# An adaLN transformer block: down products a tile later, transposing pieces between them, and scores in two pairs

## The diff under test

There are five parts.

1. The fill of G, U, D, XT and PT becomes one stream: all G and U of tile t, then the first half (h = 0) of the down products of tile t-1 with the two XT of tile t+1 between its parts, then the eight PT of tile t alternating with the parts of the second half (h = 1) of tile t-1. Before, the transposes and the down products of a tile had lists of their own that went ahead of G and U.
2. A step takes up to 2.45 units of fill instead of 2.01, and a transposing piece counts 0.2 (AT 0.3) instead of 0.4 (0.5).
3. Buffers: 5 instead of 4 of x2, two of pT instead of one, 8 instead of 12 of pr, one of xq instead of two. A piece takes the PSUM bank that was given up first, instead of the next in a ring.
4. The steps of the second layernorm stand further ahead of XT.
5. In a step whose fill counts under 1.5 units the scores are issued in two pairs: the first pair waits only for the exponential eA of the step before, then comes the fill, and the second pair waits for eB.

```diff
-NX2 = 4
-NPR = 12
+NX2 = 5
+NPR = 8
...
-COST = {"O": 2.0, "G": 1.0, "U": 1.0, "D": 1.0, "AT": 0.5, "XT": 0.4, "PT": 0.4, "WS": 0.4}
+COST = {"O": 2.0, "G": 1.0, "U": 1.0, "D": 1.0, "AT": 0.3, "XT": 0.2, "PT": 0.2, "WS": 0.2}
 PARTS = {"G": 2, "U": 2, "D": 8}
+ROOM = 2.45
+LN_GAP = 12
...
-    outs, xts, post, stream = [], [], [], []
-    for t in range(NT):
-        outs += [("O", t, h) for h in range(2)]
-        xts += [("XT", t, h) for h in range(2)]
-        stream += [(kind, t, ib) for ib in range(NIB) for kind in "GU"]
-        post += [("PT", t, ib) for ib in range(NIB)] + [("D", t, h) for h in range(2)]
+    outs = [("O", t, h) for t in range(NT) for h in range(2)]
+    lead = [("XT", t, h) for t in range(0, NT, 4) for h in range(2)]
+    stream = []
+    for t in range(NT + 1):
+        if t < NT:
+            stream += [(kind, t, ib, half) for ib in range(NIB) for kind in "GU" for half in range(2)]
+        downs = [[("D", t - 1, h, part) for part in range(8)] if t else [] for h in range(2)]
+        if (t + 1) % 4 and t + 1 < NT:
+            downs[0][2:2] = [("XT", t + 1, 0)]
+            downs[0][5:5] = [("XT", t + 1, 1)]
+        stream += downs[0]
+        for q in range(8):
+            stream += [("PT", t, q)] if t < NT else []
+            stream += downs[1][q:q + 1]
...
-        if kind == "XT":
-            if key[2]:
-                return 0
-            need = [(("O", t, 1), 6)]
-            need += [(("XT", t - 1, 1), 5)] if t else []
-            need += [(("U", t - 2, NIB - 1), 3)] if t >= 2 else []
+        if kind == "XT" and key[2] == 0:
+            need = [(("O", t, 1), 8)]
+            need += [(("G", t - 1, 0), LN_GAP)] if t % 4 else []
             return latest(*need)
...
         if kind == "PT":
-            return latest((("U", t, NIB - 1), 2 + key[2] // 3))
-        if kind == "D" and key[2] == 0:
-            return latest((("PT", t, NIB - 1), 1))
+            return latest((("U", t, NIB - 1), 3 + key[2] // 3))
         return 0
...
-    lines = (turns, sums, outs, xts, post, stream)
+    lines = (turns, sums, outs, lead, stream)
...
+        if used + COST[pick[0][0]] > ROOM or (pick[0][0] in "GUD" and used + COST[pick[0][0]] > 2.45):
+            s, used = s + 1, 0.0
+            continue
         key = pick.pop(0)
...
-    ln_at = lambda t: done[("XT", t, 0)] - 4
+    ln_at = lambda t, n: done[("XT", t, 0)] - ((7, 5, 4, 2)[n] if t % 4 == 0 else (10, 8, 6, 3)[n])
...
-    xq = [at(sa, f"xq{i}", [128, D], BF16) for i in range(2)]
+    xq = at(sa, "xq", [128, D], BF16)
...
-    pT = at(sa, "pT", [128, NIC * 128], BF16)
+    pT = [at(sa, f"pT{i}", [128, NIC * 128], BF16) for i in range(2)]
...
-        def scores(s):
+        def scores(s, apart=False, between=()):
...
             if s:
-                t.wait_ge(sm("exp_b"), s)
-            k, q, ks = kk[n % 2], qq[n % 2], slice(128 * j, 128 * (j + 1))
+                t.wait_ge(sm("exp_a" if apart else "exp_b"), s)
             t.matmul(pb0[:, 0:512], k[0:32, ks], q[0:32, :], start=True, stop=True, tile_position=(0, 0))
             t.matmul(pb0[:, 512:1024], k[64:96, ks], q[64:96, :], start=True, stop=True, tile_position=(64, 0)).then_inc(sm("sc_a"), 1)
+            for key in between:
+                piece(key)
+            if apart:
+                t.wait_ge(sm("exp_b"), s)
             t.matmul(pb1[:, 0:512], k[32:64, ks], q[32:64, :], start=True, stop=True, tile_position=(32, 0))
             t.matmul(pb1[:, 512:1024], k[96:128, ks], q[96:128, :], start=True, stop=True, tile_position=(96, 0)).then_inc(sm("sc_b"), 1)
...
             if 1 <= s <= NSTEP:
                 values(s - 1)
+            todo = fill.get(s, [])
             if s + 1 < NSTEP:
+                if sum(COST[k[0]] for k in todo) < 1.5:
+                    scores(s + 1, True, todo)
+                    continue
                 scores(s + 1)
-            for key in fill.get(s, []):
+            for key in todo:
                 piece(key)
...
         def turned_x(t, h):
             v.wait_ge(sm("xt_mm"), 2 * t + h + 1)
-            if t >= 2:
-                v.wait_ge(sm("u_mm"), NIB * (t - 1))
+            if t:
+                v.wait_ge(sm("u_mm"), NIB * t)
...
-            if t and ib == 0:
-                v.wait_ge(sm("wd_mm"), 8 * t)
+            if t >= 2 and ib == 0:
+                v.wait_ge(sm("wd_mm"), 8 * (t - 1))
```

More of the change, by code:

```diff
@@ L146, in due @@
         if kind == "AT":
[L147 to L150, removed]
+            need = [(("O", t // 2 - 1, 1), 1)] if t >= NDUO and t % NDUO == 0 else []
+            d = latest(*need) if need else 0
+            return None if d is None else max(d, duo_end(t) + AT_AFTER)
         if kind == "WS":
@@ L159, in due @@
             return None if d is None else max(d, 128 * (t // 4 + 1) + O_AFTER)
-        if kind == "XT":
-            if key[2]:
-                return 0
-            need = [(("O", t, 1), 6)]
-            need += [(("XT", t - 1, 1), 5)] if t else []
-            need += [(("U", t - 2, NIB - 1), 3)] if t >= 2 else []
-            return latest(*need)
[L167 to L171, removed]
+        if kind == "XT" and key[2] == 0:
+            need = [(("O", t, 1), 8)]
+            need += [(("G", t - 1, 0), LN_GAP)] if t % 4 else []
+            return latest(*need)
+        if kind == "G" and key[2] == 0 and key[3] == 0:
+            return latest((("XT", t, 1), 1))
         if kind == "PT":
-            return latest((("U", t, NIB - 1), 2 + key[2] // 3))
-        if kind == "D" and key[2] == 0:
-            return latest((("PT", t, NIB - 1), 1))
+            return latest((("U", t, NIB - 1), 3 + key[2] // 3))
         return 0
     s, used = 0, 0.0
-    lines = (turns, sums, outs, xts, post, stream)
+    lines = (turns, sums, outs, lead, stream)
     ready = lambda line: line and due(line[0]) is not None and due(line[0]) <= s
@@ L185, in _schedule @@
             continue
+        if used + COST[pick[0][0]] > ROOM or (pick[0][0] in "GUD" and used + COST[pick[0][0]] > 2.45):
+            s, used = s + 1, 0.0
+            continue
         key = pick.pop(0)
[L187 to L193, removed]
+        fill.setdefault(s, []).append(key)
+        used += COST[key[0]]
+        done[key[:3]] = s
     return fill
@@ L333, in _emit @@
     wgt = at(sw_, "wgt", [128, 2048], BF16)
-    at(sw_, "wpad", [128, 1024], F32)
     wqn = [at(sw_, f"wqn{i}", [128, 2048], FP8) for i in range(2)]
@@ L362, in _emit @@
     bank_of, before = {}, {}
[L363 to L371, removed]
+    last, shut, nth = {}, {}, 0
+    for s in range(last_step + 1):
+        for k in fill.get(s, []):
+            key = k[:3] if k[0] in PARTS else k
+            nth += 1
+            if key not in bank_of:
+                usable = [b for b in range(2 if s < NSTEP + 2 else 8) if shut.get(b, 0) is not None]
+                b = min(usable, key=lambda b: shut.get(b, 0))
+                bank_of[key], before[key] = b, last.get(b)
+                last[b], shut[b] = key, None
+            if k[0] not in PARTS or k[3] == PARTS[k[0]] - 1:
+                shut[bank_of[key]] = nth
     def fb(key):
@@ L515, in sp_program @@
         for i in range(NX2):
-            y.wait_ge(sm(f"out_stored{i}"), 32 * NT // NX2)
+            y.wait_ge(sm(f"out_stored{i}"), 32 * len(range(i, NT, NX2)))
     def pool_program(g):
@@ L764, in scores @@
                 t.wait_ge(sm(f"qkv_in{n % 2}"), 80 * (n // 2 + 1))
+            k, q, ks = kk[n % 2], qq[n % 2], slice(128 * j, 128 * (j + 1))
             if s:
-                t.wait_ge(sm("exp_b"), s)
-            k, q, ks = kk[n % 2], qq[n % 2], slice(128 * j, 128 * (j + 1))
+                t.wait_ge(sm("exp_a" if apart else "exp_b"), s)
             t.matmul(pb0[:, 0:512], k[0:32, ks], q[0:32, :], start=True, stop=True, tile_position=(0, 0))
             t.matmul(pb0[:, 512:1024], k[64:96, ks], q[64:96, :], start=True, stop=True, tile_position=(64, 0)).then_inc(sm("sc_a"), 1)
+            for key in between:
+                piece(key)
+            if apart:
+                t.wait_ge(sm("exp_b"), s)
             t.matmul(pb1[:, 0:512], k[32:64, ks], q[32:64, :], start=True, stop=True, tile_position=(32, 0))
@@ L797, in gate_up @@
             for kc in range(4 * half, 4 * half + 4):
-                ins = t.matmul(b, xq[c % 2][:, 128 * kc:128 * (kc + 1)], w[:, INNER * kc + 512 * ib:INNER * kc + 512 * (ib + 1)],
+                ins = t.matmul(b, xq[:, 128 * kc:128 * (kc + 1)], w[:, INNER * kc + 512 * ib:INNER * kc + 512 * (ib + 1)],
                                start=(kc == 0), stop=(kc == 7))
@@ L811, in down @@
             for ic in range(4 * part, 4 * part + 4):
-                ins = t.matmul(b, pT[:, 128 * ic:128 * (ic + 1)], wds[q % NWD][:, 512 * (ic % 8):512 * (ic % 8 + 1)],
+                ins = t.matmul(b, pT[c % 2][:, 128 * ic:128 * (ic + 1)], wds[q % NWD][:, 512 * (ic % 8):512 * (ic % 8 + 1)],
                                start=(ic == 0), stop=(ic == NIC - 1))
```

(20 more changed lines are left out.)

## The computation

```python
h = _layernorm(x) * (1 + ca) + sa
x = x + ga * attn(h)               # 16 heads, each the difference of two softmaxes
h = _layernorm(x) * (1 + cb) + sb
x = x + gb * ffn(h)
...
# attn: q, k, v = h @ Wq, h @ Wk, h @ Wv, with a rotary embedding on q and k
w = probs[:, :, 0] - lam * probs[:, :, 1]        # probs = softmax(q k^T), 32 half-heads of 32
attn = rmsnorm(w @ v) * subln_g * (1.0 - LAMBDA_INIT)
return attn @ Wo
...
# ffn: weights rounded to -1, 0, 1, activations to 8 bits with one scale for each token
gate = _silu(_bitlinear(x, w_gate))              # 1024 -> 4096
up = _bitlinear(x, w_up)                         # 1024 -> 4096
return _bitlinear(gate * up, w_down)             # 4096 -> 1024
```

## The kernel as it stood

| what | before |
|---|---|
| time, median of 3 runs | 2362.02 us (2359.35 to 2363.24) |
| the profiled execution's own time; span of its slowest core | 2366.74 us; 2365.7 us |
| busy over the span: TensorE, ScalarE, VectorE | 73%, 56%, 50% |
| stretch 560 to 760 us (first quarter of the attention): TensorE, ScalarE, VectorE busy of 200 us; granted clock | 108.27, 139.87, 109.57; 0.50 |
| stretch 760 to 960 us: the same | 140.42, 127.34, 128.02; 0.74 |
| stretch 1260 to 1500 us (attention with fill): the same, of 240 us | 205.48, 164.72, 122.30; 0.92 |
| 2060 to 2366 us (tail): TensorE busy of 306 us | 223.5 |

### Profiler output for the unedited kernel

How to read it: one execution, slowest core, us unless ns; L and a number is a source line. 1 busy time by engine, 2 the same in 40 slices (tenths; PEclk the granted TensorE clock), 3 DMA queues, 4 the chain that set the end, 5 groups by cost and what they waited for, 6 DMA issues and landing times.

```text
span 2365.7 us, 42950 instructions; the slowest of 8 cores (2343.1 to 2365.7 us)
## 1 busy us (share of the span) xinstructions
PE 1729.8 (73%) x15432; PEld 905.8 (38%) x15432; DVE 1192.4 (50%) x1914; ACT 1332.9 (56%) x1398; POOL 400.7 (17%) x452
## 2 busy tenths in 40 slices
PE   2447786455555478888977888897788889767777
PEld 1113232233333334444444444444444444423333
DVE  4352687477645676355334635523463543355544
ACT  2332465667676666767766676776676677600000
POOL 3131464132323220001011000100110010010000
PEclk8778898555555588989977998998799899878888
DMA  9969987356666740432340132243103123302222
GB/s 196 180 72 155 246 268 230 107 200 202 212 205 212 231 139 24 113 86 62 112 120 27 24 113 80 68 113 109 33 29 112 58 90 113 101 1 81 76 66 73
DMA packets 114934, 280.15 MB, mean 118 GB/s; under 512 B 12840, under 2 KB 49960, under 8 KB 106280
## 3 DMA queue, kind: packets, MB, share of 16 engines
q1 hardware_dynamic: 78840, 149.46, 22.9%
q0 software_dynamic: 35888, 127.93, 20.0%
HBM read 271.00 MB, written 25.23 MB: 125 GB/s over the span
## 4 chain that ended last, share of the span: by engine, by line
PE 47%; DVE 15%; issue 14%; DMA 11%; ACT 8%; POOL 2%; SPq 1%; DVEq 1%; ACTq 0%; POOLq 0%
PE pm L798 8%; PE pb L768 7%; ACT eB L957 7%; PE pv L798 6%; PE pvz L784 6%; PE pm L812 4%; DMA wds<-wdq 4%; PE pv L812 3%; DMA qd<-qo 3%; PE pb L798 2%; DMA wmb<-wmod 2%; DVE pr L1295 1%; DMA wfp<-wd 1%; DVE pT L1304 1%; PE pb L732 1%
## 5 line engine op out<-in xcount | busy, mean ns | idle before, releaser
L955 ACT ACTIVATE eA<-pb,mneg 128x1024 bf16<-128x1024 f32 x512 | 570.0, 1113 | 505.3 <-PE pb L769 495.7
L957 ACT ACTIVATE eB<-pb,mneg 128x1024 bf16<-128x1024 f32 x512 | 566.4, 1106 | 0.0
L768 PE MATMUL pb<-qq,kk 32*128 32x512 bf16 x512 | 231.4, 452 | 258.8 <-ACT eB L957 229.6
L784 PEld LDWEIGHTS pvz<-vv,eA 128*128 128x128 bf16 x4096 | 214.8, 110 | 174.2 <-issue 105.9
L784 PE MATMUL pvz<-vv,eA 128*128 128x65 bf16 x4096 | 250.3, 212 | 31.3 <-DVE nrm L1170 29.5
L784 PE MATMUL pvz<-vv,eB 128*128 128x65 bf16 x4096 | 250.1, 212 | 0.0
L769 PE MATMUL pb<-qq,kk 32*128 32x512 bf16 x512 | 238.3, 465 | 0.0
L770 PE MATMUL pb<-qq,kk 32*128 32x512 bf16 x512 | 238.2, 465 | 0.0
L771 PE MATMUL pb<-qq,kk 32*128 32x512 bf16 x512 | 238.1, 465 | 0.0
L586 POOL TENSOR_TENSOR dif<-nrm 128x256 f32<-128x256 f32 x64 | 56.1, 876 | 1066.4 <-DVE nrm L1170 1066.4
L784 PEld LDWEIGHTS pvz<-vv,eB 128*128 128x128 bf16 x4096 | 198.3, 111 | 0.0
(11 more groups left out here) (226 smaller groups left out, 2887.2 us busy)
## 6 DMA issues: line engine op xcount, KB each, us to landing
wds<-wdq SPq DMA_DIRECT2D x128, 512.0 KB, 4.5
wfp<-wd POOLq DMA_DIRECT2D x32, 1024.0 KB, 6.8
vv<-vd SPq DMA_DIRECT2D x64, 260.0 KB, 3.6
xt<-wg POOLq DMA_DIRECT2D x16, 1024.0 KB, 9.4
xt<-wu POOLq DMA_DIRECT2D x16, 1024.0 KB, 7.2
kk<-kd SPq DMA_DIRECT2D x128, 128.0 KB, 2.7
wfp<-wg POOLq DMA_DIRECT2D x16, 1024.0 KB, 6.2
wfp<-wu POOLq DMA_DIRECT2D x16, 1024.0 KB, 5.6
```

The source lines that it names most:

```text
L768: t.matmul(pb0[:, 0:512], k[0:32, ks], q[0:32, :], start=True, stop=True, tile_position=(0, 0))
L784: ins = t.matmul(pvz[:, o:o + VW], e[:, 512 * h + 128 * c:512 * h + 128 * (c + 1)], va, start=(j == 0 and h == 0 and c == 0), stop=(j == 7 ...
L955: s_.activation(eA[s % 2][:], pb0[:], AF.Exp, scale=float(SCAL), bias=mneg[:, 2 * p:2 * p + 1]).then_inc(sm("exp_a"), 1)
L957: s_.activation(eB[s % 2][:], pb1[:], AF.Exp, scale=float(SCAL), bias=mneg[:, 2 * p + 1:2 * p + 2]).then_inc(sm("exp_b"), 1)
```

## On the chip

The kernel now needs 4.7% less time.

| | before | after |
|---|---|---|
| median of 4 runs | 2360.68 us (2358.99 to 2363.24) | 2251.31 us (2244.52 to 2298.24) |
| ratio, with its 95% interval | | 0.9526 (0.9502 to 0.9551) |
| profiled execution; span of its slowest core | 2366.74 us; 2365.7 us | 2251.85 us; 2250.8 us |
| busy: TensorE, ScalarE, VectorE | 73%, 56%, 50% | 79%, 59%, 53% |

What follows compares the result with a forecast made beforehand. It took the ScalarE-TensorE round trip to bound the first quarter, TensorE the middle's full steps, and quantization waits the tail. Gains of 35, 25 and 45 us sum to 105 off 2362: 2257 us, 8 in 10 between 2205 and 2315.

Steps and rivals of the forecast that it cites:

- First quarter: Attention steps almost without fill: score pairs cut steps from 3.0 toward 2.5 us, some 60 us; weight rounding leaves 35 us.
- 132.3 us of waits: First quarter of the attention: ScalarE standing still for the next scores, read as 116 waits over 400 us.
- Middle: Full steps stay bound by TensorE; roomier steps carry transposes, little-fill steps gain from pairs, some transpose waits go: 25 us.
- some waits: Middle: waits of transposes on VectorE, counted within the 25 us without a size of their own.
- Tail: After the attention: down products of the tile before cover quantization waits; 306 us falls to about 245, counted as 45 us.
- fear for the clock: Tail: the clock may not hold, so 45 us was counted rather than 60.
- start and end: Tail: 20 us allowed within the forecast length of about 245 us.
- The slow side: Weight rounding holds the first quarter; fewer pr buffers and VectorE's queue add tail waits: about 2380 us; slower 0.06.

## Review

### Why the prediction was right in the sum, and where its terms were off

Forecast were 2257 us and a gain of 105 us (2205 to 2315 us); 2251 us and 109 us were measured. The sum holds, but one of its three terms was little more than half of what was measured. In the sum it doesn't show, and that is luck: the other two gave less than forecast. By the medians over the eight cores the three stretches gave 29.6, 42.8 and 38.7 us for a forecast of 35, 25 and 45 us; the figures below are those of the slowest core of each execution. Below, eA and eB are the two exponentials of a step of the attention.

**The main cause.** The order of the fill, with the down products a tile late and the transposing pieces between them, takes TensorE's waits for the quantization chain out of the stream: in the tail its waits for VectorE fell from 57.0 to 17.2 us, and in the middle those for the quantized input, product and transposes from 79.6 to 27.5 us. And the roomier steps leave many steps with no fill at all, where scores in two pairs pay. Neither half does it alone. With the pairs alone on the old order the kernel gained 1.1%, with all of the change but the pairs 1.8%, with both 4.7%. With the down products put back right behind their own tile's transposes, which then stand in a bunch, and the rest of the change kept, it took 2357.41 us instead of 2251.31 us: the whole gain but 0.2%. Of these 106 us the delay is 53 and the interleaving 53 us, since with the delay kept and the pieces in a bunch the kernel took 2304.33 us. In the middle as many waits came back in another place: those for the attention's own normalization on VectorE rose from 22.7 to 78.1 us, and with the order, the room and the buffers alone the middle gained only 13.0 us.

**First quarter, forecast -35 us, measured -26 us.** The forecast was that with the first pair of scores under eB a step falls from 3.0 us toward 2.5 us, some 60 us in all, and that the arrival of weights takes part of it back. The mechanism is the right one, and both of its sizes were too small. 109 of the 128 steps took 2.29 us on average, 2.02 and 2.54 us in turn, instead of 3.02 us: 80 us. But the other 19 took 119.8 us together, and 54 us went back. There VectorE waits for weight pieces, 81.2 us in all against 48.7 us before, its normalization comes late, and TensorE waits 51.0 us for it, against 11.0 us. With the same pieces loading only a quarter of their bytes the quarter took 327.5 us instead of 369.2 us, and TensorE waited 24.0 us. (The 132.3 us of waits that the forecast read are from 560 to 960 us, some 150 us past the end of this quarter; the quarter itself had 123.3 us.)

**Middle, forecast -25 us, measured -51 us. This is the mis-sized term.** I took roomier steps, little-fill steps and "some waits" together as 25 us. Without the pairs the middle took 1244.1 us, so the rest of the change is worth 13.0 us (1257.1 us before) and the pairs, on top of it, 37.8 us; by the medians over the eight cores 8.9 and 33.9 us. The step that failed is that I didn't count the empty steps that the change makes. By the schedule, 80 of the 384 steps from 128 on have under 1.5 units of fill, against 48 before; of these 68 hold none at all, against 27. It is mostly the room that makes them: the kernel's own dealing function gives 19 empty steps with the new order and a room of 2.01 units, and 51 with the order before, the room of 2.45 and the lower count of the pieces. No kernel with only one of the two was run. With fill in the order before, the pairs gained nothing in the middle: ScalarE's eA waited 41.5 us less and its eB 43.0 us more, and all of these waits of eB come behind steps with transposing pieces between the pairs.

**Tail, forecast -45 us, measured -43 us.** The mechanism named was the right one. TensorE's waits for the quantized input (27.3 us in three rows before) fell to 7.8 us, those for the quantized product (18.5 us) to none; together 38 us, in spite of the down products of tile 11 that now stand in the tail, 15 us by the forecast. I was wrong to fear for the clock: without the gaps it rose from 0.84 to 0.92. That 45 and 43 us agree is in part luck. The sum took 1.90 us, the length of one group of eight products, for their pace; in an unbroken stream the groups start 1.73 us apart (2042.14, 2043.87 and 2045.60 us), so four tiles take 180 us and not 198. Against that TensorE still waits 33.5 us in the tail, where the forecast had 20 us for start and end. The kernel after, tail, 30 us each in the table of stretches:

```profile
2025.00:2055.00 30.00, 25.45 (x108) 11.34 (x109) 18.57 (x31) 4.13 (x6) 0.93 (x2) 0.81 0.00 1
2055.00:2085.00 30.00, 28.09 (x160) 13.80 (x158) 22.21 (x40) 2.16 (x4) 0.00 (x0) 1.00 0.48 158
2085.00:2115.00 30.00, 29.78 (x147) 13.76 (x145) 24.42 (x47) 4.73 (x7) 0.00 (x0) 1.00 0.14 39
```

With the waits gone, the clock rises from 0.81 to 1.00, its upper level (2.4 GHz); none of the 30 us stretches of the tail before got above 0.96.

**The slow side** of the forecast (about 2380 us) named a first quarter held where it is by the rounding of the weights, and in the tail eight pr buffers instead of twelve and new waits behind VectorE. The first came true in part, by the 54 us above. Of the tail's waits after, none is for a pr buffer. What does cost there is elsewhere: 16.2 us of waits for the down weights (17.4 us before), and 7.2 and 7.8 us at the tail's start, where no earlier work is left to cover the last step of the attention and the layernorm of the tail's first tile.

**What the interleaving is worth.** I had argued only that down products cover the waits. With the down products a tile late, but the ten transposing pieces in a bunch behind them, the kernel took 2304.33 us, 53 us more. In the attention a bunch goes at the pace of VectorE's evacuations through two PSUM banks, and the scores behind it wait, ScalarE 6.33 us with them in one bunch; in the tail the down products outrun their weights (25.9 us of waits for them, against 16.2 us). So where the pieces stand matters about as much as when the data are ready. The Trainium skill, page "PSUM — Partial Sum Buffer", section "Engine vs sequencer instructions", says that matmuls start and complete in program order and that the queues of ScalarE and VectorE are strictly first in, first out. The trace agrees: in one bunch the scores came at 1339.83 us, 5.6 us after the exponential that they need had ended, and only their place behind the pieces held them.

Not tried one by one are the room of 2.45, the fifth x2 buffer, the free choice of banks and the earlier layernorm steps. All of them were kept, with the pairs, in the run without the delay and the interleaving, which was 0.2% faster than the kernel before; so they don't bring the gain by themselves, but the delay may need some of them, and the pairs need the room for their empty steps, as far as the schedule tells.

### What to carry to other kernels

Put independent big products over the time in which a quantization chain and its transposes are under way, by running the consumer one tile late with a second buffer, and deal the small pieces one by one between the big ones rather than in a bunch: with few PSUM banks a bunch runs at the pace of its evacuations, and what stands behind it waits. Splitting a wait (one pair of scores for each half of the exponentials) paid here only in steps where nothing late stands between the halves; empty such steps first, then split. Before shortening a stretch, look at what else is paced by it: here the DMA of the weights took back much of what the pairs gave.

### What the runs showed of the hardware that was not expected

The price of a short stall of TensorE is more than the stall. With ten transposing pieces in a bunch the granted clock was 1.00 in the 6 us in which the bunch began, 0.65 in the next 6 us with TensorE waiting between small products, 0.78 in the 6 us after, and then 1.00 again; eight products of 512 columns right behind the stall took 2.99 us instead of 1.90 us, and 3.57 us in the run with the delay undone as well. Over the middle the mean clock was 0.90 in the kernel after and 0.87 with the delay undone. The Trainium skill, page "TensorE: Matmul & The Clock Gate", section "What's actually happening", says that a gate lets only part of the clock pulses through, by how busy the array has been recently; the order of these rows agrees with it.

The pairs didn't bring the clock back where the fill was missing: it was 0.50, the lower level (1.2 GHz), over the whole first quarter both before and after, though TensorE's waits fell from 188.3 to 105.2 us. Even from 421 to 453 us of the kernel after, where it was busy for 29.05 of 32 us with scores and values and never stood still for more than 0.4 us, the granted clock was 0.50.
